# Root on ScalarE, ten weight units scaled later, and the limit of the mid-layer distances as a Relu on ScalarE

## What was changed

It does three things. The root is a Sqrt on ScalarE (the small addition moves into its bias) followed by a reciprocal on VectorE; since Sqrt and Tanh need different tables, a one-column activation of each function is placed so as to load the table at a chosen point. Of the 48 weight units, 38 are scaled in the group stage; four follow once all rows have been scattered, ahead of the first tile, and six between the first tiles. The limit `min(d, 2) - 2` on VectorE becomes `relu(2 - d)` on ScalarE, with the signs of what follows turned.

```diff
-WPS = 5
+UNITS_OF = (5, 5, 4, 4, 4, 3, 3, 3, 4, 3)
+LATE = 38
+BEFORE = tuple(range(LATE, LATE + 4))
+BESIDE = {0: (42, 43), 1: (44,), 3: (45,), 4: (46,), 5: (47,)}
...
+            nc.scalar.activation(sd1[p][:], mv1[p][:, :, 1], ACT.Sqrt, bias=EPS_LN).then_inc(s["sd1_ready"], 1)
...
+            nc.scalar.activation(sd2[p][:], mv2[p][:, :, 1], ACT.Sqrt, bias=EPS_LN).then_inc(s["sd2_ready"], 1)
...
+        def act_table(act, at, f):
+            nc.scalar.activation(unread[:, at:at + 1], const("ones", S)[:, 0:1], f)
...
-            pool.tensor_tensor(rstd1[p][:], ve1[p][:], const("minushalf", S), ALU.pow
-                               ).then_inc(s["rstd1_ready"], 1)
...
-            nc.vector.tensor_scalar(ve1[p][:], mv1[p][:, :, 1], EPS_LN, None, ALU.add).then_inc(s["var1"], 1)
...
         def dve_shift1(dve, g):
+            dve.wait_ge(s["sd1_ready"], g + 1)
+            nc.vector.reciprocal(rstd1[p][:], sd1[p][:]).then_inc(s["rstd1_ready"], 1)
             dve.wait_ge(s["rstd1_ready"], g + 1)
...
# sync engine
+            def late_store(n):
+                sp.wait_ge(s["w_scaled_by_dve"], n + 1)
+                sp.dma_start(w_scaled[n], wst[n % SLOTS][:, 0:BLK]).then_inc(w_stored[n % SLOTS], 16)
+            for n in BEFORE:
+                late_store(n)
...
# scalar engine, group stage
                 act_x2_again(act, it - 2)
-                act_xn(act, it)
+                if it <= NG:
+                    act_table(act, 2 * it, ACT.Sqrt)
+                    act_sd1(act, it)
+                    act_xn(act, it)
+                    act_sd2(act, it - 1)
+                    act_table(act, 2 * it + 1, ACT.Tanh)
...
# scalar engine, tile stage
                 nc.scalar.activation(dist_mid[:], dist_mid[:], ACT.Abs, bias=-2.0
                                      ).then_inc(s["fold_mid_ready"], 1)
+                act.wait_ge(s["fold_mid_ready"], t + 1)
+                if due(t):
+                    act.wait_ge(s["y_mid_ready"], t)
+                nc.scalar.activation(m_mid[:], dist_mid[:], ACT.Relu, scale=-1.0, bias=2.0
+                                     ).then_inc(s["m_mid_ready"], 1)
...
# gpsimd
             for it in range(NSTEP):
-                pool_rstd2(pool, it - 2)
                 pool_rows(pool, it - 3, 0, GB * TOPK)
-                pool_rstd1(pool, it)
...
# vector engine
-            def cut_mid(t):
-                dve.wait_ge(s["fold_mid_ready"], t + 1)
-                nc.vector.tensor_scalar(m_mid[:], dist_mid[:], 2.0, 2.0, ALU.min, ALU.subtract
...
-                nc.vector.scalar_tensor_tensor(z2_mid[:], z2_mid[:], -1.0, m_mid[:], ALU.mult, ALU.mult
+                nc.vector.tensor_tensor(z2_mid[:], z2_mid[:], m_mid[:], ALU.mult).then_inc(s["y_mid_ready"], 1)
...
+            for g in range(NG - 3, NG):
+                dve.wait_ge(rows_sent[g % 3], all_sent(g))
+            for n in BEFORE:
+                dve_unit(dve, n)
```

More of the change, by code:

```diff
@@ L45 @@
 ROOT_SIXTH = 6.0 ** -0.5
-assert NT % 2 == 0 and NG % 2 == 0
+BEFORE = tuple(range(LATE, LATE + 4))
+BESIDE = {0: (42, 43), 1: (44,), 3: (45,), 4: (46,), 5: (47,)}
+assert NT % 2 == 0 and NG % 2 == 0 and sum(UNITS_OF) == LATE
 _cols = {}
@@ L51 @@
 for _name, _n in (("ident", D), ("decay", S), ("before", S), ("ones", D), ("expert", NE),
-                  ("dump", 1), ("token", B), ("tile", NT + 1), ("half", B), ("minushalf", GB),
+                  ("dump", 1), ("token", B), ("tile", NT + 1), ("half", B),
                   ("band", S), ("b_tok", D), ("b_v", S), ("b_o", D), ("region", NE)):
@@ L77, in constants @@
     put("half", np.full((D, B), 0.5))
-    put("minushalf", np.full((D, GB), -0.5))
     put("region", np.tile(np.arange(NE) * REG, (D, 1)))
@@ L141, in audio_tower @@
         wsq = sb("wsq", [S, B])
+        unread = sb("unread", [S, 2 * NSTEP])
         wnorm = sb("wnorm", [S, B])
@@ L152, in audio_tower @@
         mv1 = [sb(f"mv1{p}", [S, GB, 2]) for p in range(2)]
-        ve1 = [sb(f"ve1{p}", [S, GB]) for p in range(2)]
+        sd1 = [sb(f"sd1{p}", [S, GB]) for p in range(2)]
         rstd1 = [sb(f"rstd1{p}", [S, GB]) for p in range(2)]
@@ L164, in audio_tower @@
         mv2 = [sb(f"mv2{p}", [S, GB, 2]) for p in range(2)]
-        ve2 = [sb(f"ve2{p}", [S, GB]) for p in range(2)]
+        sd2 = [sb(f"sd2{p}", [S, GB]) for p in range(2)]
         rstd2 = [sb(f"rstd2{p}", [S, GB]) for p in range(2)]
@@ L236, in audio_tower @@
             "wnorm_eps", "winv_ready", "wscale_ready", "wvo_done", "wvo_ready", "bvo_ready", "conv_done", "tanh_done", "y_biased", "h_ready",
-            "hb_ready", "stats1", "aggr1", "var1", "rstd1_ready", "shift1_ready", "xn_ready", "xnT_done", "xnT_ready",
-            "q_done", "k_done", "v_done", "qT_ready", "kT_ready", "v_ready", "scores_done", "am_ready", "o_done", "h2_ready", "stats2", "aggr2", "var2", "rstd2_ready", "shift2_ready",
+            "hb_ready", "stats1", "aggr1", "sd1_ready", "rstd1_ready", "shift1_ready", "xn_ready", "xnT_done", "xnT_ready",
+            "q_done", "k_done", "v_done", "qT_ready", "kT_ready", "v_ready", "scores_done", "am_ready", "o_done", "h2_ready", "stats2", "aggr2", "sd2_ready", "rstd2_ready", "shift2_ready",
             "x2_ready", "x2_copied", "ids_ready", "x2T_done", "x2T_ready", "logits_done", "lg_ready",
@@ L315, in sp_unit, with units_of @@
             sp_raw(sp, n + AHEAD)
+        def units_of(it):
+            at = sum(UNITS_OF[:it])
+            return range(at, at + UNITS_OF[it])
         def sp_weights(sp, it):
-            for n in range(it * WPS, min(it * WPS + WPS, NWB)):
+            for n in units_of(it):
                 sp_unit(sp, n)
@@ L347, in dve_unit @@
             nc.vector.tensor_tensor(to, w3, scaler, ALU.mult).then_inc(s["w_scaled_by_dve"], 1)
-        def dve_weight(dve, it, i):
-            if it * WPS + i < NWB:
-                dve_unit(dve, it * WPS + i)
         PARTS = ((0, EARLY), (EARLY, B))
@@ L521, in act_tanh, with act_sd1, act_sd2 @@
             a.then_inc(s["tanh_done"], 1)
+        def act_sd1(act, g):
+            if not 0 <= g < NG:
+                return
+            p = g % 2
+            act.wait_ge(s["aggr1"], g + 1)
+            if due(g - 1):
+                act.wait_ge(s["rstd1_ready"], g - 1)
+            nc.scalar.activation(sd1[p][:], mv1[p][:, :, 1], ACT.Sqrt, bias=EPS_LN).then_inc(s["sd1_ready"], 1)
+        def act_sd2(act, g):
+            if not 0 <= g < NG:
+                return
+            p = g % 2
+            act.wait_ge(s["aggr2"], g + 1)
+            if due(g - 1):
+                act.wait_ge(s["rstd2_ready"], g - 1)
+            nc.scalar.activation(sd2[p][:], mv2[p][:, :, 1], ACT.Sqrt, bias=EPS_LN).then_inc(s["sd2_ready"], 1)
+        def act_table(act, at, f):
+            nc.scalar.activation(unread[:, at:at + 1], const("ones", S)[:, 0:1], f)
         def act_xn(act, g):
@@ L734, in dve_moments1 @@
             i.then_inc(s["aggr1"], 1)
-            dve.wait_ge(s["aggr1"], g + 1)
-            if due(g - 1):
-                dve.wait_ge(s["rstd1_ready"], g - 1)
-            nc.vector.tensor_scalar(ve1[p][:], mv1[p][:, :, 1], EPS_LN, None, ALU.add).then_inc(s["var1"], 1)
         def dve_shift1(dve, g):
@@ L744, in dve_shift1 @@
             p = g % 2
-            dve.wait_ge(s["rstd1_ready"], g + 1)
+            dve.wait_ge(s["sd1_ready"], g + 1)
             if due(g - 1):
                 dve.wait_ge(s["xn_ready"], g - 1)
+            nc.vector.reciprocal(rstd1[p][:], sd1[p][:]).then_inc(s["rstd1_ready"], 1)
+            dve.wait_ge(s["rstd1_ready"], g + 1)
             nc.vector.scalar_tensor_tensor(shift1[p][:], mv1[p][:, :, 0], -1.0, rstd1[p][:], ALU.mult, ALU.mult
@@ L755, in dve_shift2 @@
             p = g % 2
-            dve.wait_ge(s["rstd2_ready"], g + 1)
+            dve.wait_ge(s["sd2_ready"], g + 1)
             if due(g - 1):
                 dve.wait_ge(s["x2_ready"], g - 1)
+            nc.vector.reciprocal(rstd2[p][:], sd2[p][:]).then_inc(s["rstd2_ready"], 1)
+            dve.wait_ge(s["rstd2_ready"], g + 1)
             nc.vector.scalar_tensor_tensor(shift2[p][:], mv2[p][:, :, 0], -1.0, rstd2[p][:], ALU.mult, ALU.mult
@@ L817, in dve_moments2 @@
             i.then_inc(s["aggr2"], 1)
[L818 to L821, removed]
         def dve_ids(dve, g):
@@ L994, in _ @@
                     first_blocks(t)
+                    for n in BESIDE.get(t - 1, ()):
+                        late_store(n)
             with sp.Fori(4, NT // 2 - 1) as j:
@@ L1159, in squares_mid @@
                     act.wait_ge(s["p_mid_ready"], t)
-                nc.scalar.activation(a2_mid[:], m_mid[:], ACT.Square, scale=ROOT_HALF, bias=2 * ROOT_HALF
+                nc.scalar.activation(a2_mid[:], m_mid[:], ACT.Square, scale=-ROOT_HALF, bias=2 * ROOT_HALF
                                      ).then_inc(s["a2_mid_ready"], 1)
@@ L1275, in _ @@
                 dve_shift2(dve, it - 2)
-                for i in range(4 if it > 0 else 2):
-                    dve_weight(dve, it, i)
```

(32 more changed lines are left out.)

## The program it belongs to

```python
y = tanh(conv(x) * window_scale);  h = relu(y + bias)              # 32 batches, 117 tokens, 128 wide
n = layernorm(h)                                                    # root of the variance, first time
h = h + linear_attention(n; Wq, Wk, Wv, Wo, decay 0.9)
n = layernorm(h)                                                    # root of the variance, second time
logits = n @ gate_w.T;  top 2 of 8 experts, softmax of the two
# an expert, with b_splines(x) = 8 cubic bases on a uniform grid:
kan(x)    = silu(x) @ base_w.T + b_splines(x) . (spline_w * scaler)
expert(x) = kan3(kan1(x) * kan2(x))                                 # 128 -> 256 -> 128
out = h + sum over the two experts of gate * expert(n)
```

## Baseline

| what | value |
|---|---|
| median of three runs (lowest, highest) | 1021.89 us (1018.93, 1023.76) |
| the profiled execution's own time, its span | 1024.15 us, 1022.5 us |
| busy, whole span: PE, DVE, ACT, POOL | 92%, 84%, 61%, 26% |
| 60 to 80 us: PE, DVE, ACT, POOL busy of 20 us; DMA share | 15.48, 17.96, 9.55, 14.70; 0.96 |
| 80 to 100 us: the same | 18.51, 17.06, 9.66, 14.67; 1.02 |
| 100 to 120 us: the same | 18.29, 17.12, 8.88, 14.64; 1.01 |
| 500 to 520 us: the same | 20.00, 17.39, 12.92, 4.47; 0.10 |
| chain that ended last: xn of two following groups | 76.65 and 94.42 us |
| the same: GpSimd's first root of two following groups | 126.75 and 142.99 us |
| `ye` written for two following tiles | 499.95 and 512.20 us |
| the limit of the mid-layer distances on VectorE (L1406, 128 x 1024) | 0.69 us |
| first matmul of the first tile (L1048) | 194.56 us |

### Profiler output for the unedited kernel

The page is one execution under the profiler, slowest core; times in us unless marked ns, Lnnn a source line. Parts: engine busy times, 40 slices in busy tenths (PEclk is TensorE's granted clock), DMA queues, the critical chain, the costliest instruction groups (busy, mean ns, idle before and its releaser), DMA issues.

```text
span 1022.5 us, 26670 instructions
## 1 busy us (share of the span) xinstructions
PE 941.8 (92%) x7970; PEld 914.7 (89%) x7970; DVE 856.2 (84%) x1813; ACT 628.7 (61%) x1467; POOL 265.8 (26%) x221
## 2 busy tenths in 40 slices
PE   6888863499999999999999999999999999999985
PEld 5676743499999999999999999999999999999974
DVE  3888887389888888888888888888888888888954
ACT  1334341486766677777776667777777666777731
POOL 2157777101112212121112212111111121212113
PEclk9797966599999999999999999999999999999999
DMA  8999995221000100000015685200000001000001
GB/s 330 368 369 374 374 377 203 71 85 32 11 11 10 12 12 10 13 10 10 10 23 182 212 254 167 57 13 10 10 10 10 10 10 12 11 11 12 6 3 11
DMA packets 57223, 95.36 MB, mean 93 GB/s; under 512 B 9256, under 2 KB 38920, under 8 KB 57064
## 3 DMA queue, kind: packets, MB, share of 16 engines
q1 hardware_dynamic: 42440, 86.56, 24.1%
q0 software_dynamic: 14752, 8.44, 6.1%
HBM read 267.40 MB, written 32.82 MB: 294 GB/s over the span
## 4 chain that ended last, share of the span: by engine, by line
PE 84%; DVE 5%; POOL 4%; issue 3%; DMA 2%; ACT 1%; SPq 0%; DVEq 0%; POOLq 0%
PE bank L1048 51%; PE bank L1060 26%; POOL routed L652 4%; PE bank L381 2%; PE bank L406 1%; DMA xs<-x 1%; PE bank L1037 1%; PE bank L411 1%; DMA wg<-wgate 1%; ACT xn L532 1%; PE bank L476 1%; PE bank L424 0%; DVE feat_mid L1432 0%; PE bank L435 0%; DVE feat_mid L1426 0%
## 5 line engine op out<-in xcount | busy, mean ns | idle before, releaser
L1048 PE MATMUL bank<-feat_in,wb 128*128 128x128 f32 x4752 | 544.0, 276 | 4.2 <-DVE feat_in L1386 4.2
L1048 PEld LDWEIGHTS bank<-feat_in,wb 128*128 128x128 f32 x4752 | 538.6, 193 | 4.4 <-DVE feat_in L1386 4.4
L1060 PE MATMUL bank<-wb,feat_mid 128*128 128x128 f32 x2376 | 278.4, 276 | 11.0 <-DVE feat_mid L1432 11.0
L1060 PEld LDWEIGHTS bank<-wb,feat_mid 128*128 128x128 f32 x2376 | 272.4, 193 | 11.8 <-DVE feat_mid L1432 11.8
L1233 POOL DMA_INDIRECT out<-ye,tag x66 | 124.4, 1885 | 485.6 <-ACT ye L1169 451.8
L1142 ACT ACTIVATE g<-bank 128x256 f32<-128x256 f32 x66 | 25.3, 384 | 229.8 <-PE bank L1048 229.8
L1426 DVE SCALAR_TENSOR_TENSOR feat_mid<-u_mid,p_mid 128x256 f32<-128x256 f32 x264 | 94.6, 421 | 2.3
L1110 ACT ACTIVATE dist_mid<-u_mid 128x256 f32<-128x256 f32 x264 | 87.5, 405 | 1.4 <-DVE u_mid L1394 1.4
L1241 POOL DMA_DIRECT2D tag<-routed x66 | 37.3, 566 | 187.1 <-DMA out<-ye,tag 176.0
L652 POOL DMA_INDIRECT routed<-rows,pos x64 | 79.9, 1248 | 22.8 <-issue 22.8
L1353 DVE SCALAR_TENSOR_TENSOR feat_in<-th_in,u_in 128x128 f32<-128x128 f32 x66 | 19.3, 292 | 74.1 <-PE bank L1048 74.1
(11 more groups left out here) (134 smaller groups left out, 958.7 us busy)
## 6 DMA issues: line engine op xcount, KB each, us to landing
wb<-w_scaled SPq DMA_DIRECT2D x390, 512.0 KB
wst<-wraw SPq DMA_DIRECT2D x48, 576.0 KB, 7.9
wb<-wbase SPq DMA_DIRECT2D x396, 64.0 KB
w_scaled<-wst SPq DMA_DIRECT2D x42, 512.0 KB, 8.1
xr<-routed SPq DMA_DIRECT2D x66, 64.0 KB, 1.8
xs<-x SPq DMA_DIRECT2D x8, 250.0 KB, 6.3
out<-h SPq DMA_DIRECT2D x8, 234.0 KB
tag<-routed POOLq DMA_DIRECT2D x66, 1.0 KB, 2.0
```

What stands on the lines that cost most here:

```text
L1048: mm = pe.matmul(hid_ps[p][k // 2][:, k % 2, :], wb[k][:, c, :], feat_in[p][:, c, :], start=(c == 0), stop=(c == KC - 1))
L1060: mm = pe.matmul(y_ps[p], feat_mid[p][:, c, f, :], wb[4 + f][:, c, :], start=(f == 0 and c == 0), stop=(f == 1 and c == KC - 1))
```

## A guess before measuring

It took TensorE to set the tile stage's pace, and VectorE, busy 86% to 90%, with a loop through TensorE nearly as long, the group stage's. 1021.9 - 9.5 + 1.5 + 0.4, less a little, gave about 1013.5 us, range 1006 to 1019.

## Timing with the edit

New time over old: 0.9942, so faster.

The changed kernel takes 1016.05 us (median of 8 runs, 1011.89 to 1018.09) against 1022.19 us (8 runs, 1018.93 to 1023.76): the ratio is 0.9942, 95% interval 0.9926 to 0.9959, so 6.1 us faster. The profiled execution took 1016.02 us, with a span of 1014.1 us.

The account below looks back on a forecast made before the run.

Parts of the forecast that it names:

- the ten late units: Group stage: 12.2 us of scaling taken off VectorE, of which about 1.2 us of each of eight steps returns, 9 to 10 us.
- a little: Group stage: a small unsized gain because the root no longer queues behind GpSimd's scatter, where VectorE waited 4.8 us for it.
- The loop that the prediction named: Group stage: xn, TensorE, VectorE's h2 and statistics, root, shift, xn tie the steps; TensorE's part is nearly as long as VectorE's.
- the tail: After the tiles: the limit as a Relu on ScalarE stands alone there and costs about +0.4 us.
- the gain in the group stage: Group stage: 9.5 us gained from units taken off VectorE, against 1.5 us lost to table loads.
- the table loads: Group stage: two a step, 1.28 us each; Sqrt's hides, Tanh's may cost tenths of a microsecond, 1 to 2 us in all.
- the first four late units: Before the first tile: 4.9 us from about 185.1 us fit into VectorE's idle time before its tile work at 190.75 us.
- The other six late units: In early tiles with slack: a cost of 0 to 1 us.
- nothing from 66 tiles: Tile stage: moving the limit to ScalarE gives 0 over 66 tiles, since neither ScalarE nor VectorE is the bound.

## Afterwards

### Why the prediction was right in size and wrong in its main term

**The main cause.** The root of the variance stood behind eight row scatters in GpSimd's queue, and moving it to ScalarE takes it out of there. Before, in the steps in which TensorE runs at full clock, the first root waited for the eight scatters; these waited for positions, which VectorE makes after that root's shift in its own fixed order: a loop of 16.24 us. With the root alone moved in the kernel before, the time was 1015.26 us against 1021.17, ratio 0.9942, the same ratio as the whole change. A step at full TensorE clock fell from 16.35 to 14.85 us. With the root left on GpSimd and only put ahead of the last two scatters it fell to 15.23 us. In the two slower steps of before (17.77 and 17.64 us at a clock of 0.81) the root waited 0.9 us for its input and TensorE's matmuls set the length; the changed kernel's step at 0.80 took 17.33 us, so little comes back there.

**Wrong: the ten late units.** The prediction put 9 to 10 us on the 12.2 us of weight scaling taken off VectorE, about 1.2 us a step, and only "a little" on the freed GpSimd queue: 0.8 us in its sum (1021.9 - 9.5 + 1.5 + 0.4 is 1014.3, and 1013.5 was forecast). The runs turn this round. The root alone gave 5.9 us. With all units put back and the rest as changed the ratio to the kernel before was 0.9951 (0.9932 to 0.997) against 0.9942 (0.9926 to 0.9959): some 0.9 us, less than the intervals tell apart. And a step at full clock still took 14.85 us with VectorE busy for 14.31 of it. The step failed because a busy share near 90% was taken for a bound. The loop that the prediction named (xn, TensorE, statistics, root, shift) left out that the root began only when the eight scatters had ended. VectorE's instructions fitted into waits that the loop had anyway. The trace of before held the answer: the row of waits gave only 4.8 us for VectorE's wait on the root, since VectorE had other work while the root stood in the queue, but the timeline of GpSimd shows the root starting right where the last scatter ends, at 142.99 us, with its input ready at 141.66.

The two parts do not add. With the roots put back and the late units and Relu kept, the kernel still beat the one before (1017.75 us, ratio 0.9971, 0.9947 to 0.9995), with a step at full clock of 15.97 us. Part of this is the Relu in the tail, 1.2 us. The rest fits the scatters: less scaling on VectorE stretches them less (GpSimd busy for 12.06 us of that step, 12.47 before), which loosens the same loop a little. With the root out of the loop it gave nothing that showed.

**Right in size: the gain in the group stage, by the profile.** 7.35 us were measured from first xn to the last second norm, against 9.5 less 1.5 for the loads. But 3.2 us of this lie in the first two steps, ahead of any scatter, and go with a clock of 1.00 instead of 0.80 and 0.90. So the agreement is partly chance, and so is that of the whole: a term of 9.5 us for the units that gave next to nothing stood in for one of 0.8 us for the root that gave 5.9. The medians moved by 6.1 us where 8.4 were forecast.

**Right: the table loads.** Some tenths of a microsecond a step were forecast, 1 to 2 us in all. Without the loads (and without the root) a step at full clock took 14.61 to 14.71 us instead of 14.82 to 14.85, a step at a clock of 0.89 the same 16.2 us, and the eight steps 122.26 us against 123.69 with the same group stage and the loads: 1.4 us, of which 0.6 us lie in the first six steps, whose clocks agree. A load is 1283 ns in the trace, the figure that the Trainium skill, "ScalarE: Activation LUTs", section "What ACT_TABLE_LOAD costs", gives. The Trainium skill adds there about 1380 ns of drain to every switch of table set. Here the next activation starts at 153.30 us after a load at 152.01 us, and the one before had ended at 151.99, so the trace does not show that part, and what was measured counts.

**Right: the first four late units are free where they stand.** They ran from 177.96 to 182.59 us, and VectorE still waited 2.02 us after them. **Missed: what the late units cost around it.** From the last second norm to the first hidden matmul the four profiled kernels with late units (the changed one, with the roots put back, with the limit put back, without table loads) took 33.96 to 34.35 us, three without them (the one before, the root alone moved, all units put back) 33.31 to 33.62: 0.3 to 1.0 us. In the changed kernel the last unit and its store and load stand between the final positions (164.43 us) and the pad rows (168.24 us), 3.8 us; before it was 1.4 us. That this order is the cause was not tried. The other six late units, 0 to 1 us by forecast, cost little: among the first tiles TensorE waits 0.36 to 0.40 us for a tile's rows in each of these four kernels and in none of the others.

**Right: nothing from 66 tiles.** 766.60 against 766.61 us, with ScalarE busy for 1.06 us more a tile. **Wrong in sign: the tail.** 0.4 us of loss was forecast, since the Relu is longer than VectorE's limit; it saved 1.2 us. In the tail the chain runs through VectorE, where the limit stood between two instructions of the chain, and ScalarE has time. With the limit alone put back, two waits between TensorE's last passes were 4.91 and 8.72 us again instead of 4.44 and 8.03. In the time of the whole kernel this drowns: with the limit put back the ratio to the kernel before was 0.9931 (0.9911 to 0.9952), even the lower, against 0.9942, intervals overlapping.

### What to carry to other kernels

An engine that is busy for 90% of a step need not bound it; look for the loop instead: follow one instruction to its next turn and see at what it starts, and compare that with when its input was ready. A short instruction that others wait for should not stand in an in-order queue behind long ones, and it can be worth moving it even to an engine where it costs table loads. Changes that loosen the same loop do not add, so each is tried alone before it is kept; and steps are compared at the same granted clock.

### What the runs showed of the hardware

The granted clock goes with the spread. With the same code in the group stage (the changed kernel, and the same with the limit back on VectorE) the eight steps took 127.39 us in one execution and 123.69 in another; a step with the root on ScalarE took 14.82 to 14.85 us at a granted clock of 1.00 (2.4 GHz throughout), 16.20 to 16.31 us at 0.89 to 0.90, and 17.33 us at 0.80 (part of the step at 1.2 GHz). TensorE was busy for 14.8 of the 16.2 us of such a step, and what made its clock fall in one execution and not in the next was not found. How much of the 6 us comes by way of the clock was not separated: of the four steps with scatters and full work the one before ran two at 0.81, the one with the root alone moved none below 0.89. The eight runs of the changed kernel roughly follow the clock: the shortest took 1011.89 us at a mean clock of 0.965, the longest 1018.09 us at 0.958.

GpSimd's instructions are stretched while VectorE runs its 128 x 1024 scaling: in the kernel before a scatter takes 1.72 to 1.98 us beside units from 129.89 to 135.72 us, and 0.97 us after. With the first root put ahead of the last two scatters, the second root, a power that otherwise takes 1.04 us, took 2.13 us where a scaling of 1.21 us began with it. By the Trainium skill, "SBUF — State Buffer", section "SBUF: two separate sides", VectorE and GpSimd share one pair of ports under an exclusive lock; a VectorE instruction with two inputs in SBUF takes it against a GpSimd instruction that reads SBUF. The scaling has two such inputs and the power reads SBUF, and the trace agrees: 2.13 us are about 1.21 and 1.04 one after the other. That the scatters are longer for the same reason is not shown.
